# Splitting the value block over two steps also where a small piece of TensorE work stands between

**Trace summary.** One profiled execution on the slowest core, in us unless ns is written; L12 is line 12 of the kernel. 1 busy time (PEld: TensorE's weight loads), 2 busy tenths in 40 slices (PEclk: granted clock), 3 DMA queues, 4 the chain that ended last, 5 costly groups with the idle time before them and its releaser, 6 DMA issues. The chain is left out here.

```text
span 4380.4 us, 73920 instructions
## 1 busy us (share of the span) xinstructions
PE 4235.6 (97%) x27340; PEld 2198.1 (50%) x27340; DVE 3429.6 (78%) x6626; ACT 2977.7 (68%) x5618; POOL 1623.4 (37%) x1352
## 2 busy tenths in 40 slices
PE   6999999999999999999999999999994999999998
PEld 2334343433333343434333333434332899999997
DVE  6888989898998898998989988898972554555543
ACT  0777877777877878787778778787883444444443
POOL 2212423332423424233324233242213455555555
PEclk6999999999999999999999999999997999999999
DMA  3777323232322233222323222332211556565564
GB/s 56 180 167 162 70 40 60 40 57 42 45 40 40 45 46 54 40 41 40 45 42 48 40 40 42 45 56 41 31 26 44 90 107 108 106 109 97 107 112 63
DMA packets 223990, 291.74 MB, mean 67 GB/s; under 512 B 36880, under 2 KB 189200, under 8 KB 223632
## 3 DMA queue, kind: packets, MB, share of 16 engines
q1 hardware_dynamic: 158544, 221.28, 27.4%
q0 software_dynamic: 64512, 64.16, 10.6%
q10 hardware_dynamic: 576, 1.57, 0.3%
HBM read 77.24 MB, written 135.33 MB: 49 GB/s over the span
## 5 line engine op out<-in xcount | busy, mean ns | idle before, releaser
L679 DVE TENSOR_REDUCE half_max<-s_ps 128x1 f32<-128x512 f32 x4096 | 2596.9, 684 | 334.9 <-PE s_ps L833 329.3
L553 ACT ACTIVATE probs<-s_ps 128x512 f32<-128x512 f32 x4096 | 2215.1, 599 | 608.2 <-PE s_ps L840 579.3
L833 PE MATMUL s_ps<-k_stack,q_stack 48*128 48x512 f32 x4096 | 1538.7, 457 | 32.1 <-DMA q_stack<-qk_part 15.2
L840 PE MATMUL s_ps<-q_stack,k_stack 50*128 50x512 f32 x4096 | 1526.0, 450 | 11.6 <-DMA k_stack<-qk_part 10.6
L840 PEld LDWEIGHTS s_ps<-q_stack,k_stack 50*128 50x128 f32 x4096 | 644.3, 185 | 1187.5 <-ACT probs L553 938.0
L866 PE MATMUL o_ps<-probs,v_sb 128*32 128x512 f32 (+1 forms) x8920 | 1112.5, 571 | 0.5 <-ACT probs L553 0.5
L973 POOL DMA_INDIRECT out_rows<-y,token_of x320 | 522.2, 1632 | 472.8 <-DVE y L1053 215.4
L833 PEld LDWEIGHTS s_ps<-k_stack,q_stack 48*128 48x128 f32 x4096 | 634.4, 187 | 103.7 <-DVE half_max L679 76.8
L412 POOL TENSOR_TENSOR qk_part<-qk_full,qk_part 128x512 fp32r<-128x512 f32 x128 | 164.2, 1283 | 1175.7 <-ACT qk_part L492 1175.3
L1018 ACT ACTIVATE hid_full<-hid_ps 128x512 f32<-128x512 f32 x320 | 191.6, 599 | 543.7 <-PE hid_ps L1093 543.7
L1105 PE MATMUL y_ps<-w,hid 128*128 128x256 f32 x3840 | 479.6, 285 | 0.0
(11 more groups left out here) (137 smaller groups left out, 2904.9 us busy)
## 6 DMA issues: line engine op xcount, KB each, us to landing
q_stack<-qk_part SPq DMA_DIRECT2D x384, 128.0 KB, 6.0
k_stack<-qk_part SPq DMA_DIRECT2D x372, 128.0 KB, 6.4
slot_rows<-empty SPq DMA_DIRECT2D x80, 516.0 KB, 9.7
rows<-slot_rows SPq DMA_DIRECT2D x80, 516.0 KB, 4.5
out_rows<-h SPq DMA_DIRECT2D x16, 1024.0 KB, 9.9
w_raw<-in_w SPq DMA_DIRECT2D x32, 512.0 KB, 6.1
out_rows<-y,token_of POOLq DMA_INDIRECT x320, 3.8
slot_rows<-xn,slot_at POOLq DMA_INDIRECT x256, 2.1
```

The source lines that it names most:

```text
L553: act.activation(probs[(t // 2) % 2][:, 2 * hp + i, :], s2_ps[:, ((w * WIN + t) * 2 + i) % RING, :], ACT.Exp, scale=HD ** -0.5).then_inc(e ...
L679: dve.tensor_reduce(half_max[u % 2][:, at, step % 2:step % 2 + 1], s1_ps[:, (u * SC + step * 2 + i) % RING, :], AX.X, ALU.max).then_inc(s1 ...
L833: pe.matmul(s1_ps[:, block % RING, :], q_stack[gb][at:at + KQ, pair * N + n * P:pair * N + n * P + P], k_stack[gb][at:at + KQ, cols:cols + ...
L840: pe.matmul(s2_ps[:, block % RING, :], k_stack[g][at:at + KS, hp * N + mt * P:hp * N + mt * P + P], q_stack[g][at:at + KS, cols:cols + 512 ...
```

**Starting point.**

| what | value |
|---|---|
| median of three runs | 4379.1 us |
| profiled execution, its own time | 4382.09 us |
| its span | 4380.4 us |
| granted TensorE clock, mean | 0.98 |
| TensorE, matmuls busy | 4235.6 us, 97% |
| VectorE busy | 3429.6 us, 78% |
| ScalarE busy | 2977.7 us, 68% |
| value matmuls, L866 | x8920, 1112.5 us busy, 571 ns each |
| exponentials, L553 | x4096, 2215.1 us busy, 599 ns each |
| reductions for the maximum, L679 | x4096, 2596.9 us busy, 684 ns each |
| 1968 to 2169 us (201.00 us, one batch) | TensorE 199.59, VectorE 181.10, ScalarE 159.39 us busy |

**Reference program.**

```python
h = take(table, x) + bias
qkv = layernorm(h) @ w_qkv.T + b_qkv                  # 16 heads, 16 wide
scores = einsum('bhnd,bhmd->bhnm', q, k) * 16 ** -0.5
attn = softmax(scores)
h = h + einsum('bhnm,bhmd->bhnd', attn, v) @ w_out.T + b_out
xf = layernorm(h)
probs = sigmoid(xf @ gate_w.T); top 2 experts of each token, ranks, capacity
h = h + weighted sum of (gelu(xf @ w1[e]) @ w2[e]) of its two experts
```

**Change tried.** The condition for going in halves no longer asks whether a small piece stands at the even step. A middle key tile's value block now always goes as columns 0 to 255 behind the scores of the even step and columns 256 to 511 behind those of the odd step. In an even step that has a small piece, the first half comes after the scores and ahead of the small piece. The wait ahead of either half is unchanged, for all four exponentials of the pair of steps before.

```diff
@@ -848,9 +848,8 @@
                         if cur:
                             scores_less_max(1)
 
-                        work = small_work(t // 2 * 2)
                         lp = t // 2 - 1
-                        halves = cur and not (work is not None and here(flags, work[1])) and 0 < lp % NT < NT - 1
+                        halves = cur and 0 < lp % NT < NT - 1
                         if (t % 2 == 1 or halves) and (cur if lp >= 0 else prv):
```

**Outcome.** Change in run time: +2.9%.

| | before | after |
|---|---|---|
| median | 4380.27 us (4 runs) | 4506.94 us (4 runs, 4497.69 to 4511.65) |
| ratio | | 1.0286, 95% interval 1.0267 to 1.0304 |
| span of the profiled execution | 4380.4 us | 4503.7 us |
| TensorE matmuls busy | 4235.6 us | 4358.0 us |
| VectorE, ScalarE busy | 3429.6, 2977.7 us | 3434.7, 2998.8 us |

The change makes the kernel slower by 127 us. Nearly all of it shows as TensorE time: its busy time grows by 122 us, that of VectorE by 5 and of ScalarE by 21. 14336 records are the 8192 of 1024 whole blocks and 8 for each of 768 split ones, as counted.

A forecast was written before the change was run, and what follows sets the result against it. The prediction took TensorE to bound the kernel where the change acts. It summed 4379 + 97 (fixed cost of split blocks) + 58 (waits behind query-key copies) = 4534 us, likely between 4475 and 4570.

The forecast's parts named there:

- step 3: Behind the query-key copies, the first half waits for the exponentials just before: some 0.5 us, 128 times, 58 us counted.
- Step 1: In a steady batch TensorE is busy 199.59 of 201.00 us and bounds the kernel; no work moves to another engine.
- Step 2: On TensorE, 677 more split value blocks cost 0.15 us more each: 102 us, of which 97 are counted.
- The strongest way to the other side: Halves even out the steps, TensorE's 23 us idle returns, the fixed part hides: 4356 us; chance of faster 0.02.

**Why the prediction was right, and where it was not.**

The time was forecast at 4534 us (4475 to 4570) and measured at 4507, against 4380 before: ratio 1.0286, interval 1.0267 to 1.0304.

**The main cause.** TensorE is the busy engine of a batch (199.9 of 201.3 us), and a value block in two halves that stand apart costs it 0.57 us twice, where the whole block costs 0.99 to 1.00. That 0.14 us is the price of one more separate run of value matmuls among other work. In a batch 39 of the 44 newly split blocks pay it, which is about 88 of the 127 us over 16 batches. It is not the price of more or shorter matmuls: with the same halves right behind each other in one step, the kernel took 4388.4 us beside 4383.7, and the sixteen records took 1.00 us. With the halves in one step but score blocks between them it took 4573.2 us beside 4382.7. There most such steps grew from 1.66 to about 2.0 us, 0.14 of it in the values and 0.2 in the scores, which had become two runs as well. With the small piece of TensorE work put ahead of the first half, which leaves every half in its step and takes the waits away, 4463.7 us were left beside 4383.7, 80 us. That is this cost, less some 5 us for a wait for VectorE that the kernel before has and this run has not. The other 39 us of the change are waits (step 3).

**Step 1, that TensorE bounds and nothing is won back: right in the main.** A batch went from 201.3 to 208.8 us, TensorE's busy share stayed above 99%, and its idle time went from 1.41 to 1.13 us. Busy time hides short waits, though, and two kinds of them did go. Beside a max turn (a small transpose of the row maxima, four times a batch) a score block had waited for VectorE, and the step took 1.81 us for the usual 1.67. Once a batch such a wait had cost 0.41.

**Step 2, 677 more split blocks at 0.15 us, 97 us: right in kind, somewhat too large in size.** The count is exact (8920 to 14336 records, 8 for each block). The plain pairs of steps grew by 0.14 us, and those beside a max turn by nothing, since a wait for VectorE of about the same size is gone there. The prediction took the excess of a half over half a block as the fixed part of a block. The runs showed that it belongs to the change from one kind of work to another. In this change the two go together, so the sum held; in another they need not.

**Step 3, a stall behind the query-key copies, 128 times, 58 us: the wait and its size were right, the count was not, and a second wait was missed.** The prediction let the first half wait for the exponentials of the step before, which come late because ScalarE first copies a query-key piece (0.69 and 0.68 us), and put this at 0.5 us. It is 0.51: they end 2.35 us after that step began (2.5 had been forecast), and the half starts 0.05 us behind the last of them. But it happens in five steps of a batch, not eight. In the other three the pair of steps in which ScalarE copies holds the first block of a group of eight, which stays whole, so that the step of the copies stays 1.66 us long, and the half behind it loses only some 0.07 us. One of the five takes the place of the wait for VectorE. Together the waits are about 39 us and not 58.

The wait that was missed is that of a score block. The step of the copies has shrunk from 1.66 to 1.23 us, and the fourth score block of the next step finds its bank, of a ring of three, still unread: it starts 0.69 us behind the step and not 0.34. With the block behind the copies made whole again, so that no half waited, 0.45 of the 0.51 us stayed and the kernel took 4475.5 us. So the two waits stand side by side and neither can be taken away alone: without the half the ring still costs 0.45, and with a larger ring the half would still wait for its exponentials, which is worked out from their ends and was not run. What helps is what takes the cause of both away. With the step of the copies made long again the kernel took 4456.0 us, 51 under the change, though that puts back only 5 of 44 blocks of a batch. With the piece ahead of the half, and so the copies earlier, it took 4463.7 us, 43 under the change.

**The sum.** 88 and 39 us over 4380 make the 4507 measured, where 97 and 58 had been forecast. Both terms were too large, the second by its count.

**The strongest way to the other side**, that even steps return TensorE's idle time, did not happen. The fixed cost hid only in five blocks of a batch, four of them beside the max turns.

The Trainium skill, "TensorE: Matmul & The Clock Gate", section "Step-by-step: what each phase is for", says that TensorE pulls a weight load ahead of matmuls in flight when the row groups do not conflict or the load goes to the background buffer. The traces agree for loads within a run: with the halves right behind each other, their sixteen loads go in 0.59 us under the matmuls, which take 1.07. At a change of kind they show none pulled ahead: behind that value run the first score load and its own matmul both start at 2011.40, and in the kernel before the first load of each new kind starts within 0.01 us of its matmul, from 800 to 3200 us. That this is why the change of kind costs was not tried by itself.

**What to carry to other kernels.**

Before work is split to even out the steps of a full engine, look at the stretches of the timeline, from the start of one kind of matmul to the start of the next, and not at the mean of one record: each separate run has a price of its own (0.14 us for values here, 0.2 for scores), while halves next to each other cost next to nothing (5 us for 677 blocks). Then look at what the shortened step stood over. A step that covered a long copy of another engine paid for that engine's backlog. Once it is shorter, more than one thing can be held up at once, here the half's own input and a ring bank that the split work never touches, and a run that takes one of them away shows how large the other is, and not how small the first was.

**What had not been expected of the hardware.**

In the changed kernel's trace the granted clock fell to 0.50 of full speed, 1.2 GHz, in one stretch in the middle of the attention. The stretches around it, by the engines' busy time (columns as above):

```profile
2376.00:2391.40 15.40, 13.39 (x123) 5.94 (x121) 13.90 (x35) 10.76 (x21) 3.07 (x3) 1.00 0.84 103
...
2391.40:2404.80 13.40, 13.40 (x81) 4.39 (x73) 8.30 (x15) 7.23 (x15) 7.99 (x11) 0.50 0.04 4
```

And TensorE's longest wait of the steady batches, just ahead of it, in its timeline:

```profile
2390.43 0.50 PE L840 MATMUL s_ps<-q_stack,k_stack 50*128 50x512 f32 x1 [1.66 <-DMA k_stack<-qk_part]
```

TensorE had just waited 1.66 us for a transfer; the clock fell 1 us after it went on, and stayed low for 13.4 us while TensorE was busy throughout. That batch took 215.2 us where its neighbours took 209. Of the 6 us, 5.6 are in the six steps behind the wait, so they are the clock's and not the wait's. Two other traces have such a wait in the attention and then a fall: 1.75 us with the block behind the copies whole, and 1.67 us with both halves in the odd step. There the clock was low for only 3.4 us. But the wait does not decide it: in the changed kernel TensorE waited 2.09 us for the same kind of transfer at 300 us, and the clock stayed at 1.00. The four runs of the change go with their mean clock, 4497.69 us at 0.981 and 4511.65 us at 0.978.
